# A two-layer recurrent mixture kernel: the first layer's gate rows by DMA, routing and shift re-cut

### Which function is being tuned?

```python
# layer 0, router and experts; t runs over 2048 tokens
scores = sigmoid(x @ gate_w.T)                 # [t, 32]
topk_idx, topk_w = choose(scores + gate_bias)  # best 2 groups of 4, then best 8
topk_w = 2.5 * topk_w / (topk_w.sum(-1) + 1e-20)
outs = (silu(g) * u) @ expert_down             # per expert e, [t, 128]
final = sum over e of topk_w[t, e] * outs[e, t]
# layer 1, scan over tokens: nine levels, d = 1, 2, 4 ... 256
shifted = concatenate([ident, x[:, :-d]], axis=1)
x = combine(shifted, x, W)
```

### What does the change do?

The gates of a block are stored once to DRAM as 32 rows of 512 in float32, and for units from the fourth on each expert's row is loaded back over 64 partitions into one of three buffers; the first three units of the first block still take a product, now in float32. The bf16 parts and their sums go. Routing steps of the next block move some units earlier, and its gates are turned at unit 12 (TensorE) and copied at unit 13 (ScalarE), where both were at 15. Block 0's logits go to a bank of their own and have their own exponential. GpSimd splits the last 12 units' weights in three pieces each. The shift by one token is cut into 112 and 15 partitions, and the first two shifts are queued among the gate rows.

```diff
+            def rows_of_gates(n):
+                b, p = divmod(n, PAIRS)
+                if p == 0:
+                    sp.wait_ge(s("g0T_cp"), b + 1)
+                    sp.dma_start(gates_d[b], gate0T[:, b % 2]).then_inc(s("st_gates"), 16)
+                    sp.wait_ge(s("st_gates"), 16 * (b + 1))
+                if n < RING:
+                    return
+                after(sp, s("h0_done"), n - RING + 1 if n >= 2 * RING else 0)
+                for m in range(2):
+                    sp.dma_start(gate_rows[n % RING][m * I0:(m + 1) * I0],
+                                 gates_d[b, 2 * p + m].partition_broadcast(I0)).then_inc(s(f"ld_rows{n % RING}"), 16)
...
+                if d == 1:
+                    sp.dma_start(left_tok[d:P - 15, b], state_ext[0:P - 16, b, 1:TB + 1]).then_inc(s(f"ld_left{b}"), 16)
+                    sp.dma_start(left_tok[P - 15:P, b], state_ext[P - 16:P - 1, b, 1:TB + 1]).then_inc(s(f"ld_left{b}"), 16)
+                elif d < P:
+                    sp.dma_start(left_tok[d:P, b], state_ext[0:P - d, b, 1:TB + 1]).then_inc(s(f"ld_left{b}"), 16)
                 if d < P:
-                    sp.dma_start(left_tok[d:P, b], state_ext[0:P - d, b, 1:TB + 1]).then_inc(s(f"ld_left{b}"), 16)
                     sp.dma_start(left_tok[0:d, b], state_ext[P - d:P, b, 0:TB]).then_inc(s(f"ld_left{b}"), 16)
...
             sp.wait_ge(s("ld_identity"), 16 * B)
+            for n in range(B * PAIRS):
+                if n == 2 * PAIRS + 4:
+                    shift(0)
+                elif n == 3 * PAIRS + 4:
+                    shift(1)
+                rows_of_gates(n)
             for k in range(LEVELS * B):
-                shift(k)
+                if k > 1:
+                    shift(k)
...
-            split_weights(0, wg, slice(5, UNITS), 4)
             pool.wait_ge(s("ld_wu"), 16)
-            split_weights(1, wu, slice(5, UNITS), 5)
+            for n in range(3):
+                split_weights(0, wg, slice(5 + 4 * n, 9 + 4 * n), 4 + 2 * n)
+                split_weights(1, wu, slice(5 + 4 * n, 9 + 4 * n), 5 + 2 * n)
...
             tokens_to_channels0(0)
-            tokens_to_channels0(1)
             pe.wait_ge(s("ld_gate0"), 16 * 2)
             router_logits0(0)
+            tokens_to_channels0(1)
             tokens_to_channels0(2)
...
-            def gate_rows(n):
-                b, p = divmod(n, PAIRS)
-                if p == 0:
-                    pe.wait_ge(s("g0T_cp"), b + 1)
+            def gate_products(n):
                 after(pe, s("h0_done"), n)
-                sel = pair_row[:, 2 * p:2 * p + 2].rearrange("p e i -> p (e i)")
-                mm(bank[GB][:], sel, gate0T[:, b * N:(b + 1) * N]).then_inc(s("gb_mm"), 1)
+                mm(bank[GB][:], unit_sel[:, n * P:(n + 1) * P], gate0T[:, 0]).then_inc(s("gb_mm"), 1)
...
-                    gate_rows(n)
+                    if n == 0:
+                        pe.wait_ge(s("g0T_cp"), 1)
+                    if n < RING:
+                        gate_products(n)
...
+            act.wait_ge(s("logit_mm"), 1)
+            a.activation(exp0[:, 0:TB].rearrange("p t e -> p (t e)"), bank[U[1]][:, 0:TB * E0], ACT.Exp, scale=-1.0).then_inc(s("sig_done"), 1)
...
-            a.activation(exp0[:].rearrange("p t e -> p (t e)"), bank[AT][:], ACT.Exp, scale=-1.0).then_inc(s("sig_done"), 1)
+            a.activation(exp0[:, TB:].rearrange("p t e -> p (t e)"), bank[AT][:, TB * E0:], ACT.Exp, scale=-1.0).then_inc(s("sig_done"), 1)
...
             route_groups(0)
             route_tops(0)
+            dve.wait_ge(s("const"), CONSTS)
+            dve.wait_ge(s("ld_attn"), LD_ATTN)
+            tt(attn_w[:, 0:5], attn_w[:, 0:5], ident[:].unsqueeze(1).broadcast_to([P, 5, P]), ALU.add).then_inc(s("wfold"), 1)
+            ts(wo_g[:], attn_w[:, 5], cols[:, LN_G:LN_G + 1], None, ALU.mult).then_inc(s("wog_done"), 1)
...
-                dve.wait_ge(s("gb_mm"), n + 1)
+                if n < RING:
+                    dve.wait_ge(s("gb_mm"), n + 1)
+                else:
+                    dve.wait_ge(s(f"ld_rows{n % RING}"), 32 * (n // RING))
                 if n >= RING:
                     dve.wait_ge(s("dn_mm"), downs(n - RING))
-                tt(h0[:, n % RING], silu_gu[:, i % 2], bank[GB][:], ALU.mult).then_inc(s("h0_done"), 1)
+                tt(h0[:, n % RING], silu_gu[:, i % 2], gate_rows[n % RING] if n >= RING else bank[GB][:], ALU.mult).then_inc(s("h0_done"), 1)
```

More of the change, by code:

```diff
@@ L41 @@
 EXP_LN = "natural_log_exp_and_others"
-SHARED = 23500
+SHARED = 24600
 POLAR = [(8.51425808, -25.281576, 18.7673094), (4.2570752, -3.16016629, 0.586476766),
@@ L192, in build @@
         gate0 = carve(0, [P, TB, E0])
[L193 to L196, removed]
+        gates_tok = carve(0, [P, TB, E0])
+        unit_sel = carve(0, [P, RING * P])[0:E0]
+        gate_rows = [carve(0, [P, N])]
+        gate0T = sb("gate0T", [E0, 2, N])
+        gates_d = nc.dram_tensor("gate_rows0", (B, E0, N), F32, kind="Internal").ap()
         silu_g = carve(0, [P, 2, N])
@@ L207, in build @@
         polar_b = carve(0, [P, P])
+        gate_rows += [carve(0, [P, N]), carve(0, [P, N])]
         polar_sq = silu_gu[:, 0, 0:P]
@@ L358, in _ @@
             pool.wait_ge(cdone, IDENT_READY)
[L359 to L369, removed]
+            g.tensor_copy(unit_sel.rearrange("k (e i) -> k e i", i=I0),
+                          ident[0:E0, 0:2 * RING].unsqueeze(2).broadcast_to([E0, 2 * RING, I0])).then_inc(cdone, 1)
             hm = head_mask[:].rearrange("p (h d) -> p h d", h=HEADS)
@@ L481, in sum_inputs @@
             def sum_inputs(k, b):
-                pool.wait_ge(s(f"ld_left{b}"), 32 * (k // B + 1))
+                pool.wait_ge(s(f"ld_left{b}"), 32 * (k // B + 1) + 16)
                 pool.wait_ge(s("xtok_done"), k + 1)
@@ L585, in token_sums @@
                 if b == 1:
-                    pe.wait_ge(s("sig_done"), 1)
+                    pe.wait_ge(s("sig_done"), 2)
                 after(pe, s("gram_cp"), b - 1)
@@ L602, in shared_unit @@
                 pe.wait_ge(s("xnT_lo_done"), b + 1)
+                if b == 1:
+                    pe.wait_ge(s("sig_done"), 1)
                 gate_up(b, 0, b)
             tokens_to_channels0(0)
-            tokens_to_channels0(1)
             pe.wait_ge(s("ld_gate0"), 16 * 2)
             router_logits0(0)
+            tokens_to_channels0(1)
             tokens_to_channels0(2)
@@ L774, in extras @@
                     scan_input(b - 1, MISC)
-                if p == 15 and b < B - 1:
+                if p == 12 and b < B - 1:
                     gates_to_rows(b + 1)
@@ L1054, in extras @@
                     scan_input_out(b - 1, MISC)
-                if p == 15 and b < B - 1:
+                if p == 13 and b < B - 1:
                     gates_out0(b + 1)
@@ L1063, in gates_out0 @@
                 act.wait_ge(s("g0T_mm"), b + 1)
-                a.copy(gate0T[:, b * N:(b + 1) * N], bank[MISC if b == 0 else AT][:].bitcast(BF16)[0:3 * E0, 0:N]).then_inc(s("g0T_cp"), 1)
+                after(act, s("st_gates"), 16 * (b - 1))
+                a.copy(gate0T[:, b % 2], bank[MISC if b == 0 else AT][0:E0, :]).then_inc(s("g0T_cp"), 1)
             silu_gate(2)
@@ L1088, in left_out @@
             def left_out(k, b):
-                act.wait_ge(s(f"ld_left{b}"), 32 * (k // B + 1))
+                act.wait_ge(s(f"ld_left{b}"), 32 * (k // B + 1) + 16)
                 after(act, s("prod_done"), k)
@@ L1233, in shared_hidden @@
                 tt(h_shared[:, b], silu_g[:, b % 2], bank[U[b % 2]][:], ALU.mult).then_inc(s("gu_done"), 1)
[L1236 removed]
+            STEPS = 16
             def route_groups(b):
                 step, n, tiles = s("route0_step"), STEPS * b, slice(b * TB, (b + 1) * TB)
[L1240 removed]
+                dve.wait_ge(s("sig_done"), 1 if b == 0 else 2)
                 ts(exp0_1[:], exp0[:, tiles], 1.0, None, ALU.add).then_inc(step, 1)
@@ L1305, in route_gates @@
                 dve.wait_ge(step, n + 16)
[L1306 to L1317, removed]
+                after(dve, s("g0T_mm"), b)
+                stt(gates_tok[:], gate0[:], ROUTED, wrec[:].unsqueeze(2).broadcast_to([P, TB, E0]), ALU.mult, ALU.mult).then_inc(s("parts_done"), 1)
             route_groups(0)
             route_tops(0)
+            dve.wait_ge(s("const"), CONSTS)
+            dve.wait_ge(s("ld_attn"), LD_ATTN)
+            tt(attn_w[:, 0:5], attn_w[:, 0:5], ident[:].unsqueeze(1).broadcast_to([P, 5, P]), ALU.add).then_inc(s("wfold"), 1)
+            ts(wo_g[:], attn_w[:, 5], cols[:, LN_G:LN_G + 1], None, ALU.mult).then_inc(s("wog_done"), 1)
+            dve.wait_ge(s("const"), CONSTS)
             route_masks(0)
@@ L1439, in extras @@
                         route_masks(b + 1)
+                    elif p == 7:
+                        route_ranks(b + 1)
                     elif p == 8:
-                        route_ranks(b + 1)
+                        route_best(b + 1)
                     elif p == 9:
```

(6 more changed lines are left out.)

24 lines of the change are left out of this document (7 added, 17 removed).

### What does the profiler show before the change?

How to read it: one execution, slowest core, us unless ns; L and a number is a source line. 1 busy time by engine, 2 the same in 40 slices (tenths; PEclk the granted TensorE clock), 3 DMA queues, 4 the chain that set the end, 5 groups by cost and what they waited for, 6 DMA issues and landing times.

```text
span 583.8 us, 8819 instructions
## 1 busy us (share of the span) xinstructions
PE 523.2 (90%) x2918; PEld 406.9 (70%) x2918; DVE 478.0 (82%) x882; ACT 292.1 (50%) x792; POOL 378.7 (65%) x326
## 2 busy tenths in 40 slices
PE   3978999999999999578799999999999999999854
PEld 3745666666666666366678888878878888887733
DVE  7677786877776567996988999999999999999945
ACT  3432342243235234444566776676676677667423
POOL 6930010021203445685799999999999999999951
PEclk9989999999999999868799999999999999999859
DMA  7530000000000000001011011101101110110002
GB/s 231 170 145 0 2 1 1 1 1 11 9 0 4 16 1 1 15 18 41 18 56 32 26 54 37 55 19 55 38 20 54 37 42 33 37 37 20 20 0 72
DMA packets 16601, 20.81 MB, mean 36 GB/s; under 512 B 2344, under 2 KB 10160, under 8 KB 16428
## 3 DMA queue, kind: packets, MB, share of 16 engines
q1 hardware_dynamic: 16556, 20.26, 11.4%
HBM read 9.76 MB, written 1.05 MB: 19 GB/s over the span
## 4 chain that ended last, share of the span: by engine, by line
PE 61%; ACT 18%; DVE 12%; issue 5%; DMA 3%; POOLq 0%; POOL 0%; ACTq 0%; SPq 0%; DVEq 0%
PE bank L563 59%; ACT shared L1116 6%; ACT bank L1125 4%; ACT shared L1086 3%; DMA left_tok<-state_ext 2%; ACT z_ln L1108 2%; PE bank L566 2%; DVE bank L1521 2%; DVE shared L1546 1%; DVE shared L1515 1%; DVE shared L1265 1%; DVE z_ms L1535 1%; DVE ln_stats L1198 1%; DMA x<-in_x 0%; DVE shared L1348 0%
## 5 line engine op out<-in xcount | busy, mean ns | idle before, releaser
L563 PE MATMUL bank<-xnT_lo,wgu_hi 128*128 128x512 f32 x264 | 121.1, 459 | 6.1 <-DVE h_shared L1233 3.6
L563 PE MATMUL bank<-w,shared 128*128 128x128 f32 x1024 | 124.2, 280 | 0.3
L563 PEld LDWEIGHTS bank<-w,shared 128*128 128x128 f32 x1024 | 118.3, 194 | 6.1 <-ACT shared L1116 6.0
L563 PE MATMUL bank<-xnT_hi,wgu_lo 128*128 128x512 f32 x264 | 106.1, 402 | 0.0
L563 PE MATMUL bank<-xnT_hi,wgu_hi 128*128 128x512 f32 x264 | 105.3, 399 | 0.0
L501 POOL TENSOR_TENSOR shared<-shared 128x1024 f32<-128x1024 f32 x36 | 86.1, 2393 | 15.2 <-DVE shared L1546 15.2
L563 PE MATMUL bank<-shared 128*128 128x512 f32 (+3 forms) x280 | 89.2, 442 | 1.2 <-ACT shared L966 1.2
L988 ACT ACTIVATE shared<-bank 128x512 f32<-128x512 f32 x68 | 40.7, 598 | 97.0 <-PE bank L563 92.3
L1546 DVE TENSOR_TENSOR shared<-shared,bank 128x2048 f32<-128x2048 f32 x36 | 82.0, 2278 | 1.8 <-PE bank L563 1.8
L1521 DVE TENSOR_REDUCE bank<-shared 128x64 f32<-128x2048 f32 x36 | 82.4, 2289 | 0.2
L1116 ACT ACTIVATE shared<-bank,b 128x512 f32<-128x512 f32 x128 | 82.0, 700 | 0.2
(11 more groups left out here) (176 smaller groups left out, 799.2 us busy)
## 6 DMA issues: line engine op xcount, KB each, us to landing
w<-in_w SPq DMA_DIRECT2D x8, 256.0 KB, 2.7
shared<-in_w SPq DMA_DIRECT2D x1, 2048.0 KB, 9.4
left_tok<-state_ext SPq DMA_DIRECT2D x16, 128.0 KB
left_tok<-state_ext SPq DMA_DIRECT2D x8, 192.0 KB
shared<-in_wd SPq DMA_DIRECT2D x1, 1088.0 KB, 12.1
x<-in_x SPq DMA_DIRECT2D x4, 256.0 KB, 3.6
out<-x SPq DMA_DIRECT2D x4, 256.0 KB, 2.3
left_tok<-state_ext SPq DMA_DIRECT2D x4, 254.0 KB
```

The source lines that it names most:

```text
L563: return nc.tensor.matmul(out, lhsT, rhs, start=start, stop=stop)
```

### How fast was the old version?

| what | value |
|---|---|
| median of three runs | 585.0 us |
| the profiled execution, its own time | 585.52 us |
| its span | 583.8 us, mean granted clock 0.96 |
| PE / DVE / ACT / POOL busy | 523.2 / 478.0 / 292.1 / 378.7 us |
| stage 22 to 45 us: PE / DVE busy of 23.00 | 17.44 / 17.00 us, clock 0.93 |
| stage 144 to 193 us (one block's 16 units): PE / DVE busy of 49.00 | 48.70 / 35.73 us, clock 1.00 |
| stage 238 to 290 us (hand-over to the scan): PE / DVE busy of 52.00 | 36.70 / 45.32 us, clock 0.79 |
| DMA, stage 144 to 193 us | share 0.02, 6 GB/s |
| weight load of 256 KB from DRAM, median from issue to landing | 2.7 us |

### What happened to the run time?

The kernel now needs 3.0% less time.

The kernel after took 566.94 us (median, 566.2 to 568.29), the kernel before 585.36 on the same chip (581.9 to 586.77): a ratio of 0.9696 (95% interval 0.965 to 0.9743). The profiled execution took 567.0 us with a span of 565.3, against 585.52 and 583.8 before. The prediction said 566 us, within 559 to 576. The total was right, but its parts were not all right.

A forecast was written before the change was run, and what follows sets the result against it. TensorE was taken to set the pace of the first layer's routed units. 14.0 - 2.4 + 3.5 + 4.7 - 1 = 18.8 us gained, so 585.0 becomes about 566 us, range 559 to 576.

The forecast's parts named there:

- The products: First layer's routed units: 61 of 64 gate products leave TensorE's path at 0.23 us each, 14.0 us gained.
- Late rows: Routed units: a store and two issues come first at each batch's start; 1 us allowed as lost.
- The strongest way to slower: Routed units: row loads as slow as the one-token shift, 5.0 us a unit, near 690 us; slower by over 1%: 0.07.
- The rival: Routed units: a pair of row loads takes about 13 us, three buffers turn in some 15 us; slower by over 1%: 0.07.
- The three float32 gate products: First three routed units: gate products become float32, 1.02 us each instead of 0.23, at most 2.4 us given back.
- The prologue: Before the routed units: routing block 0 from its own exponential frees most of TensorE's waits of 1.81 and 1.78 us, 3.5 us.
- The shift: Hand-over to the scan: cutting 127 partitions into 112 and 15 spreads the copy over more DMA engines, 4.7 us gained.

### Why was the prediction right, and which of its terms were not?

The change brought the kernel from 585.36 to 566.94 us, and the main cause is that 61 gate products left TensorE, which set the pace of the routed units: from the fourth to the 63rd of 64 units the time fell from 179.78 to 167.28 us, 12.5 of the 18.5 us by which the span shrank.

**The products, predicted at 61 x 0.23 = 14.0 us.** The mechanism is shown and the size is a little off: that stretch holds 59 of the products, so 13.6 us were due there. With the same products left out of the kernel before, and no loads at all, it took 168.32 us, 11.5 less or 0.19 us a product. The remaining 1.0 us of the 12.5 came with something else in the change, perhaps the bf16 sums gone from VectorE or the turn of the gates three units sooner; no run separates them.

**Late rows, predicted at 1 us lost.** There were none. With 116 of the 122 loads left out the same stretch took 167.32 us, with all of them 167.28; every row load landed within 3.7 us of its issue, and cutting each load in two left the time as it was (566.4 us). TensorE was busy 45.52 of 46.00 us from 144 to 190 at full granted clock.

**The strongest way to slower, 690 us.** The prediction feared that row loads could be as slow as the one-token shift. They were not, as a load goes to 64 partitions. Cut into 61 and 3 partitions they are: the kernel took 1038.8 us. The rival named the right danger but priced it as a latency that three buffers share; it is a throughput, 25 GB/s with 0.07 of the DMA engines busy, and at that rate a unit's 262,144 bytes take 10.5 us however many buffers there are.

**The three float32 gate products, predicted at 2.4 us.** The first three units took 2.83 us more (11.55 to 14.38). TensorE's waits between these products are no part of it: 0.66 us for the copy of the gates and 0.85 for VectorE, where they were 0.76 and 0.85 before. Its rate is a part: behind these products it started the next ones 0.42 us apart instead of 0.23, and the granted clock of the stretch was 0.88. At 1.00 the price comes out as predicted: the old kernel without the later products took 10.45 us there and the new one without the later row loads 12.83, 2.38 more, and in the latter the next product started 1.05 us after a float32 gate product. That the price fits is in part luck. It was the printed duration of a float32 product, 1.02 us, in a row where the next product started 0.46 us later. With the third unit's products issued ahead of the gate products, and a bank of its own for the second, the stretch took 12.51 us.

**The prologue, predicted at 3.5 us.** It gave 2.10, and that is a sum of two parts which the prediction did not tell apart. The waits that it named are gone: before, TensorE waited 1.78 and 1.81 us for VectorE ahead of the first routed unit, and after it does not wait there. From TensorE's first product for the third block's shared expert (which every token takes) to the first routed unit it was 9.76 us before and 4.80 after, 4.96 less (4.1 and 4.3 less against two other kernels with the old start). But TensorE came to that product 2.86 us later, at 33.73 us against 30.87, as the products ahead of it had started 0.43 us apart instead of 0.23. The granted clock is printed as 1.00 there, so why is open; five other kernels with the same start came to it between 31.04 and 33.20 us. The prediction had no term for TensorE's rate.

The step that failed is the reason given for the gain. The prediction held that block 0's own exponential frees VectorE and, through it, TensorE. With the single exponential put back into the new kernel, and with it the old order of the logits and of the fold of the attention weights, VectorE waited 4.58 us for it again, but the same stretch took 6.19 us. So these account for 1.4 us of the 5.0, and the rest came with other parts of the change. The rows point to two. A VectorE instruction with two SBUF inputs ended with the GpSimd subtraction beside it: 2.54 and 3.38 us next to subtractions of 3.44 and 3.43, and 0.94 us next to a piece of 1.26. The Trainium skill, "GPSIMD Engine Reference", section "Specifications", says that GpSimd's SBUF interfaces are shared with VectorE and that a VectorE instruction with two SBUF inputs contends for them; the trace agrees in these three pairs. And the chain from the gates to their transposes has one VectorE instruction where it had five: with the single exponential VectorE came from the second to the third block's shared product in 2.40 us, before in 3.46. Neither was undone alone, so this is argued from rows and not shown.

The kernel with the single exponential was 7.3 us slower than the kernel after (574.27 us). Most of that stood behind the prologue: the first three units took 17.68 us, with TensorE's products farther apart until 53 us, the first three slots of the scan 1.8 us more, and the rest of the scan 4.3 us more with the same instructions. That TensorE comes out of a stretch with waits at the lower rate was no part of the prediction.

**The shift, predicted at 4.7 us.** It gave 4.29 us in the first three slots of the scan, and 4.33 us when only the cut was made in the old kernel, which then took 580.36 us (before, on the same chip: 584.63). The timelines show the wait gone: 4.68 us before, 0.32 after.

What the prediction missed here is larger than the term itself. The first two shifts are now queued among the row loads. With the whole change but the shift in one copy of 127 partitions the kernel took 583.67 us, next to nothing gained (before, on the same chip: 584.63): row loads landed up to 9.6 us after issue, VectorE stood 4.18 us for one, and the routed units lost 10.5 us in two places. So the cut is not a separate gain of 4 us but what the gate rows by DMA depend on, with the shifts queued as they are; the whole shift in another queue or behind the loads was not tried. With a cut at 113 instead of 112 the kernel took 579.19 us. The Trainium skill, "DMA: Bandwidth & Descriptors", section "Why a DMA increments its semaphore by 16 and not by 1", says that a copy runs on the largest number of engines up to 16 that divides the slowest dimension of both sides, and gives 1 for 127 partitions. The trace agrees: 113 (a prime number) was slow and 112 quick, and 61-partition loads kept 0.07 of the DMA engines busy, about one of 16.

**What was missed, and cancelled.** Two stretches are in no term. From the 63rd unit to the scan the kernel takes 1.40 us more: the gated product now reads two SBUF tiles and not a PSUM bank, and beside GpSimd it took 1.69 and 1.10 us in place of 0.69, as the timeline of the kernel after shows:

```profile
220.75 1.29 POOL L462 TENSOR_TENSOR shared<-shared 128x512 f32<-128x512 f32 x1
220.89 1.69 DVE L1368 TENSOR_TENSOR shared<-shared 128x512 f32<-128x512 f32 x1
...
224.37 1.27 POOL L468 TENSOR_TENSOR xnT_lo<-xnT,xnT_hi 128x512 fp32r<-128x512 f32 x1
225.09 1.10 DVE L1368 TENSOR_TENSOR shared<-shared 128x512 f32<-128x512 f32 x1
```

While TensorE sets the pace this costs nothing (the product's mean rose from 687 to 790 ns in the units that became quicker); at the end of the last block VectorE's chain is the path. And after the fourth slot the kernel takes 3.84 us less with the same instructions. Over all the kernels run, that remainder lay between 302.3 and 307.1 us. The mean granted clock differs between them as well (0.968 in the kernel after, 0.942 with the single exponential), so this is no gain of the change that could have been summed from rows. The terms missed by -1.5 us in the products, +1 in the late rows, -0.4 in the first units, -1.4 in the prologue (itself +1.5 and -2.9), -0.4 in the shift; -1.4 and +3.8 were in none: together -0.3, from 18.8 to 18.5. The total was right partly because errors cancelled.

### What carries over to other kernels?

Where one engine sets the pace, a broadcast over partitions can go from its products to DMA through DRAM, here at no cost, as long as every copy in that queue spreads over many DMA engines: count the partitions of each copy, also of the copies that only pass by, since here one on a single engine held back the loads queued behind it. Before crediting a gain to a named wait, put the wait back and compare a stretch that begins behind what else differs: here the first routed unit came at 37.31 us with the old exponential and at 38.53 without, only because TensorE was 2.6 us ahead by then; the stretch that the exponential bears on was 1.4 us longer. A product moved from PSUM inputs to two SBUF inputs should be looked at wherever GpSimd runs beside it and VectorE is the path.

### What did the hardware show that was not expected?

- A shift cut at 113 partitions was nearly as slow as one of 127, and 112 was quick: 579.19, 583.67 and 566.94 us for the same kernel. A single engine moved 25 GB/s.
- Extra products raised TensorE's rate where they stood, and the total did not fall. With 14 of them at the start, four transposes took 0.63 us at 7.84 us of the span (1.09 without), but behind waits of 0.89 and 1.30 us four took 1.11 and 1.12 again. With seven at the hand-over the router's products took 2.00 us instead of 3.07, and the ones behind them started 0.43 us apart. With six ahead of the last value products these took 3.60 us instead of 6.34, but began 2.70 us later, behind the extra ones. In the kernel after, the granted clock over the 4 us of the hand-over was 0.53, that is near the lower of its two levels, 1.2 of 2.4 GHz:

```profile
246.00:250.00 4.00, 4.00 (x19) 3.71 (x19) 2.77 (x12) 0.98 (x6) 3.92 (x3) 0.53 0.46 129
```

- The same instructions after the hand-over took from 302.3 to 307.1 us in different kernels, 1.6%, and with the same start the first routed unit came anywhere from 35.84 to 38.53 us. A version's gain of one or two us is not to be read from the total alone, but from the stretch that was changed.
